# Row facts kept beside their rows, gather issued ahead of scatter, and seven experts' output weights loaded during the gated stage

**Trace summary.** How to read it: one execution, slowest core, us unless ns; L and a number is a source line. 1 busy time by engine, 2 the same in 40 slices (tenths; PEclk the granted TensorE clock), 3 DMA queues, 4 the chain that set the end, 5 groups by cost and what they waited for, 6 DMA issues and landing times. The chain is left out here.

```text
span 1292.2 us, 20798 instructions
## 1 busy us (share of the span) xinstructions
PE 975.8 (76%) x7684; PEld 712.6 (55%) x7684; DVE 639.5 (49%) x1202; ACT 447.3 (35%) x791; POOL 255.9 (20%) x310
## 2 busy tenths in 40 slices
PE   1059488829999942999986478888888755999886
PEld 1059466623444432988876144545555435988875
DVE  7976346659999861333322433444434254433231
ACT  0046233439888630222221133333332221322221
POOL 1500000000000001344442212212221102444431
PEclk9579788968999985999999578878888666999998
DMA  1000230000000069011110900000000063101110
GB/s 42 0 1 0 57 152 1 0 5 1 1 0 0 1 247 389 22 33 27 30 30 7 366 27 1 2 0 0 0 0 1 1 260 153 31 30 34 34 21 4
DMA packets 20767, 64.88 MB, mean 50 GB/s; under 512 B 7933, under 2 KB 12287, under 8 KB 15712
## 3 DMA queue, kind: packets, MB, share of 16 engines
q1 hardware_dynamic: 14400, 53.50, 10.7%
q0 software_dynamic: 6016, 10.47, 3.2%
q10 hardware_dynamic: 288, 0.07, 0.0%
HBM read 55.39 MB, written 10.45 MB: 51 GB/s over the span
## 5 line engine op out<-in xcount | busy, mean ns | idle before, releaser
L975 PE MATMUL gatec_s_ps<-gatec_e,gatec_diag 64*64 64x512 f32 x1024 | 119.1, 604 | 22.2 <-DVE gatec_diag L887 22.2
L938 ACT ACTIVATE gatec_e<-gatec_e 128x2048 f32<-128x2048 f32 x64 | 120.1, 1907 | 23.7 <-DVE gatec_e L879 23.1
L1422 ACT ACTIVATE moe1c_hid<-moe1c_h_ps,moe1c_wa 128x128 f32<-128x128 f32 x192 | 54.7, 368 | 166.8 <-PE moe1c_h_ps L1512 166.8
L1422 ACT ACTIVATE moe0c_hid<-moe0c_h_ps,moe0c_wa 128x128 f32<-128x128 f32 x184 | 52.4, 368 | 170.3 <-PE moe0c_h_ps L1512 170.3
L1512 PE MATMUL moe0c_h_ps<-moe0c_xt,moe0c_wa 128*128 128x128 f32 x736 | 91.7, 286 | 14.1 <-DMA moe_w_all<-f_w 13.5
L1512 PEld LDWEIGHTS moe0c_h_ps<-moe0c_xt,moe0c_wa 128*128 128x128 f32 x736 | 91.3, 202 | 15.8 <-issue 14.7
L451 PE MATMUL s4b_prod<-s4b_vd,s4b_cw 128*64 128x64 f32 x1024 | 60.9, 226 | 50.1 <-DVE s4b_cw L416 50.1
L1524 PE MATMUL moe1c_y_ps<-moe_w_all,moe1c_hid 128*128 x384 | 90.0, 389 | 8.4 <-ACT moe1c_hid L1422 4.9
L1751 DVE TENSOR_REDUCE attn_qk<-attn_s_ps 128x4 f32<-128x512 f32 x64 | 58.4, 955 | 74.4 <-PE attn_s_ps L1928 74.1
L1512 PEld LDWEIGHTS moe1c_h_ps<-moe1c_xt,moe1c_wa 128*128 128x128 f32 x768 | 91.8, 196 | 2.9 <-issue 1.8
L1512 PE MATMUL moe1c_h_ps<-moe1c_xt,moe1c_wa 128*128 128x128 f32 x768 | 92.2, 280 | 1.2 <-DVE moe1c_xt L1368 1.2
(11 more groups left out here) (425 smaller groups left out, 1666.5 us busy)
## 6 DMA issues: line engine op xcount, KB each, us to landing
moe_w_all<-f_w SPq DMA_DIRECT2D x17, 1024.0 KB, 26.6
tower_w_all<-f_w SPq DMA_DIRECT2D x9, 1028.0 KB, 16.8
moe_w_all<-f_w SPq DMA_DIRECT2D x8, 1028.0 KB, 14.9
gate_ab<-a_neg SPq DMA_DIRECT2D x1, 4096.0 KB, 12.3
rows<-tower_h SPq DMA_DIRECT2D x2, 2048.0 KB, 7.4
tower_h<-h_mid SPq DMA_DIRECT2D x1, 1536.0 KB, 10.6
moe_b_all<-f_b SPq DMA_DIRECT2D x1, 1152.0 KB, 11.7
s4a_xt<-x SPq DMA_DIRECT2D x1, 1024.0 KB, 5.4
```

What stands on the lines that cost most here:

```text
L938: nc.scalar.activation(part, part, ACT.Exp).then_inc(e_ready, 1)
L975: last = mm(s_ps[par][to, r, cols], lhs[of], rhs[of, cols], start=start, stop=stop)
L1422: nc.scalar.activation(hid[:, par, m], h_ps[par][:, m], gelu, bias=wa[:, par, DC * FF + m:DC * FF + m + 1]).then_inc(hid_ready, 1)
```

**Starting point.**

| What | Before |
|---|---|
| Median of the timed runs | 1289.04 us |
| The profiled execution's own time, and its span | 1294.7 us, 1292.2 us |
| Busy: PE, DVE, ACT, POOL | 975.8, 639.5, 447.3, 255.9 us |
| Mean granted TensorE clock | 0.864 |
| First and last scatter of moe0 (L1161) | 529.36 and 705.18 us |
| First and last scatter of moe1 (L1161) | 1097.63 and 1283.74 us |
| DMA traffic from 480 to 510 us | 405 to 419 GB/s, all 16 engines busy |
| First `from_row` of moe0 ready (L1343) | 481.07 us |
| First gather of moe1 (L1155) | 1072.43 us |
| Facts gather, median from issue to landing | 2.7 us |
| VectorE's wait for the facts gather at L1362 | 87.0 us in moe0, 98.5 us in moe1 |

**Computes.**

```python
# experts of layer 0 (t: 2048 x 256, E = 8, F = 1024)
logits = t @ switch_w + switch_b
route_prob = softmax(logits)
route_prob_max = max(route_prob); routes = argmax(route_prob)
for e in range(8):
    h = gelu(t @ w1[e] + b1[e])
    y = h @ w2[e] + b2[e]
    out = where(routes == e, y, out)
out = out * route_prob_max

# experts of layer 1: each row goes to its first choice, if that expert has fewer than cap rows,
# else to its second, else to the fallback (sw1, sb1, sw2, sb2)
h = gelu(xf @ w1[e] + b1[e])            # exact gelu
y = h @ w2[e] + b2[e]
```

**Change tried.** Three things are done.

1. The tile of rows gets four more columns, 260 instead of 256. The facts are written into them, the stored copy in DRAM has 260 columns as well, and one gather brings rows and facts. The store of the rows is issued by ScalarE once the facts are made, no longer by the sync engine at the start of the stage. The facts tensor, its store and its gather are gone.
2. GpSimd issues four gathers ahead instead of three, and inside the loop it waits for block j, gathers block j+4 and then scatters block j. Before, it gathered block j+3, waited for block j and scattered it, so that the gather of block j+4 came behind that scatter.
3. The two halves of the gated layer (`xc`, `sz`) lie interleaved in one tile, and as each pair of row tiles is used up in its last stage, the w2 of one of the first seven experts of moe0 is loaded over it. The eighth is loaded in moe0 as before, behind w1 and b2. TensorE waits for w2 only ahead of its first `down`.

Beside these, the sync engine clears the spent semaphores after its loads instead of ahead of them, and the constant tile of ones is made again in each expert stage.

```diff
@@ -38,6 +38,8 @@
 BLOCKS = NT + NE
+FW = 4
+EARLY = 7
 LN2_HI = 0.693359375
@@ -131,11 +133,12 @@
 
-    ones, strict_h, ones_h, slot_no, block_no, place, iota_e, rwc = tables
+    strict_h, ones_h, slot_no, block_no, place, iota_e, rwc = tables
     sb, ps, sem = memory(nc, C, "const")
...
     strict = sb("strict", [P, P])
+    ones = sb("ones", [P, P])
     slot_i = sb("slot_i", [P, P], I32)
@@ -531,13 +534,13 @@
 
-def gated_layer(nc, h, ident, w_in, conv_w, gamma, beta, gamma_col, beta_col, w_x, a_param, d_param, w_out, a_neg):
+def gated_layer(nc, h, ident, w_in, conv_w, gamma, beta, gamma_col, beta_col, w_x, a_param, d_param, w_out, a_neg,
+                room, next_w2, next_w2_all, next_w2_loaded):
 
...
         sb, ps, sem = memory(nc, ctx, "gate")
-        xc = sb("xc", [P, NT, DI])
-        sz = sb("sz", [P, NT, DI])
+        xc, sz = room[:, :, 0], room[:, :, 1]
         ab = sb("ab", [P, NA * DI])
@@ -861,6 +864,12 @@
 
+                @block.sync
+                def _(sp):
+                    for e_no in range(EARLY):
+                        sp.wait_ge(acc_ready, upto(2 * e_no + 1))
+                        sp.dma_start(next_w2_all[:, e_no].rearrange("p m d -> p (m d)"), next_w2[e_no]).then_inc(next_w2_loaded, 16)
+
                 @block.vector
@@ -1028,8 +1037,8 @@
 
-def experts(nc, h, ident, tables, stage, rw, rb, router_loaded, capacity, groups, w1, w2, b2, gelu,
-            rows, facts, result, y, y_stored, spent, early=None):
+def experts(nc, h_all, ident, tables, stage, rw, rb, router_loaded, capacity, groups, w1, w2, b2, gelu,
+            rows, result, y, y_stored, spent, w1_early=None, w2_early=None):
 
@@ -1040,24 +1049,23 @@
     Q = 4
-    FW = 4
-    ones, strict_h, ones_h, slot_no, block_no, place, iota_e, rwc = tables
+    h, fact = h_all[:, :, 0:DM], h_all[:, :, DM:DM + FW]
+    strict_h, ones_h, slot_no, block_no, place, iota_e, rwc = tables
     with ExitStack() as ctx:
         sb, ps, sem = memory(nc, ctx, stage)
-        w1_all = sb("w1_all", [P, G, WA]) if early is None else early[0]
-        w2_all = sb("w2_all", [P, G, FC, DM])
+        w1_all = sb("w1_all", [P, G, WA]) if w1_early is None else w1_early[0]
+        w2_all = sb("w2_all", [P, G, FC, DM]) if w2_early is None else w2_early[0]
         b2_all = sb("b2_all", [P, G, DM])
...
         to_row = sb("to_row", [P, NBLK], I32)
-        own_facts = sb("own_facts", [P, NBLK, FW])
         with ExitStack() as ctx2:
...
             lc = sb("lc", [P, Q, P])
+            ones = sb("ones", [P, P])
             six = sb("six", [P, NT, 6])
             s_sum, s_diff, s_var, s_root = (sb(n, [P, NT]) for n in ("sum_", "diff", "var", "root"))
-            fact = sb("fact", [P, NT, FW])
             logits = sb("logits", [P, NT, NE])
@@ -1089,7 +1097,7 @@
             wa = sb("wa", [P, 2, WA])
-            x = sb("x", [P, XB, DM])
+            x = sb("x", [P, XB, DM + FW])
             xn = sb("xn", [P, 2, DM])
@@ -1098,12 +1106,13 @@
         sb, ps, sem = memory(nc, ctx, stage + "s")
-        w2_loaded, rows_stored, facts_stored = (sem(n) for n in ("w2_loaded", "rows_stored", "facts_stored"))
-        w1_loaded = sem("w1_loaded") if early is None else early[1]
+        rows_stored, b2_loaded = sem("rows_stored"), sem("b2_loaded")
+        w1_loaded = sem("w1_loaded") if w1_early is None else w1_early[1]
+        w2_loaded = sem("w2_loaded") if w2_early is None else w2_early[1]
         cleared, means_done, centred, a_turned, a_copied, l_done, l_copied, lt_turned = (
             sem(n) for n in ("cleared", "means_done", "centred", "a_turned", "a_copied", "l_done", "l_copied", "lt_turned"))
-        chain, var_ready, root_ready, facts_ready, exped = (
-            sem(n) for n in ("chain", "var_ready", "root_ready", "facts_ready", "exped"))
+        chain, var_ready, root_ready, rows_ready, exped = (
+            sem(n) for n in ("chain", "var_ready", "root_ready", "rows_ready", "exped"))
         hot_ready, ranked, parted, slots_ready, ids_ready, ids_done, from_ready, owner_ready = (
@@ -1124,49 +1133,44 @@
             def _(sp):
-                for done_with in spent:
-                    sp.sem_clear(done_with)
-                sp.dma_start(rows.rearrange("(p t) d -> p t d", t=NT), h[:]).then_inc(rows_stored, 16)
-                if early is None:
+                if w1_early is None:
                     for e in range(G):
...
                 sp.dma_start(b2_all[:].rearrange("p e d -> p (e d)"),
-                             b2.rearrange("e d -> (e d)").partition_broadcast(P)).then_inc(w2_loaded, 16)
-                for e in range(G):
+                             b2.rearrange("e d -> (e d)").partition_broadcast(P)).then_inc(b2_loaded, 16)
+                for e in range(0 if w2_early is None else w2_early[2], G):
                     sp.dma_start(w2_all[:, e].rearrange("p m d -> p (m d)"), w2[e]).then_inc(w2_loaded, 16)
+                for done_with in spent:
+                    sp.sem_clear(done_with)
 
...
                 g = nc.gpsimd
+                g.memset(ones[:], 1.0).then_inc(cleared, 1)
                 for buf in scans:
...
                     g.memset(buf[:, NT], 0.0).then_inc(cleared, 1)
-                g.memset(fact[:], 0.0).then_inc(cleared, 1)
+                g.memset(fact, 0.0).then_inc(cleared, 1)
 
                 pool.wait_ge(rows_stored, 16)
-                pool.wait_ge(facts_stored, 16)
                 pool.wait_ge(from_ready, 1)
...
                 def gather(j):
-                    if j >= XB:
-                        pool.wait_ge(y_ready, j - XB + 1)
                     at = bass.IndirectOffsetOnAxis(ap=from_row[:, j:j + 1].bitcast(U32), axis=0)
                     nc.gpsimd.indirect_dma_start(x[:, j % XB], None, rows, at).then_inc(x_loaded[j % XB], 16)
-                    at = bass.IndirectOffsetOnAxis(ap=from_row[:, j:j + 1].bitcast(U32), axis=0)
-                    nc.gpsimd.indirect_dma_start(own_facts[:, j], None, facts, at).then_inc(x_loaded[j % XB], 16)
 
                 def scatter(j):
-                    pool.wait_ge(y_ready, j + 1)
                     nc.gpsimd.indirect_dma_start(
...
 
-                for j in range(XB - 1):
+                for j in range(XB):
                     gather(j)
                 for j in range(NBLK):
-                    if j + XB - 1 < NBLK:
-                        gather(j + XB - 1)
+                    pool.wait_ge(y_ready, j + 1)
+                    if j + XB < NBLK:
+                        gather(j + XB)
                     scatter(j)
@@ -1192,7 +1196,7 @@
                 settled()
-                dve.wait_ge(cleared, 6)
+                dve.wait_ge(cleared, 7)
                 mean, rstd = fact[:, :, 0], fact[:, :, 1]
@@ -1215,7 +1219,7 @@
                 if capacity is not None:
-                    dve.sem_inc(facts_ready, 1)
+                    dve.sem_inc(rows_ready, 1)
 
@@ -1266,7 +1270,7 @@
                     settled()
-                    v.reciprocal(fact[:, :, 2], prob[:]).then_inc(facts_ready, 1)
+                    v.reciprocal(fact[:, :, 2], prob[:]).then_inc(rows_ready, 1)
                     dve.wait_ge(ranked, 1)
@@ -1356,10 +1360,10 @@
                     v.tensor_copy(wa[:, par], w1_all[:, bass.ds(e, 1)].rearrange("p e n -> p (e n)")).then_inc(wa_ready, 1)
-                    dve.wait_ge(x_loaded[j % XB], 32 * (j // XB + 1))
+                    dve.wait_ge(x_loaded[j % XB], 16 * (j // XB + 1))
                     if j >= 2:
                         dve.wait_ge(x_turned, j - 1)
-                    v.tensor_scalar(xn[:, par], x[:, j % XB], own_facts[:, j, 0:1], own_facts[:, j, 1:2],
+                    v.tensor_scalar(xn[:, par], x[:, j % XB, 0:DM], x[:, j % XB, DM:DM + 1], x[:, j % XB, DM + 1:DM + 2],
                                     op0=ALU.subtract, op1=ALU.mult).then_inc(xn_ready, 1)
@@ -1376,14 +1380,14 @@
                     dve.wait_ge(y_summed, j + 1)
-                    scale = own_facts[:, j, 2:3] if capacity is None else 1.0
-                    v.scalar_tensor_tensor(y[:, par], y[:, par], scale, x[:, j % XB], op0=ALU.mult,
+                    scale = x[:, j % XB, DM + 2:DM + 3] if capacity is None else 1.0
+                    v.scalar_tensor_tensor(y[:, par], y[:, par], scale, x[:, j % XB, 0:DM], op0=ALU.mult,
                                            op1=ALU.add).then_inc(y_ready, 1)
...
                     turned_over(j)
-                dve.wait_ge(w2_loaded, 16 * (G + 1))
+                dve.wait_ge(b2_loaded, 16)
                 for j in range(NBLK):
@@ -1409,8 +1413,9 @@
                     nc.scalar.activation(work[:], work[:], ACT.Exp).then_inc(exped, 1)
-                act.wait_ge(facts_ready, 1)
-                act.dma_start(facts.rearrange("(p t) k -> p t k", t=NT), fact[:]).then_inc(facts_stored, 16)
+                act.wait_ge(rows_ready, 1)
+                act.dma_start(rows.rearrange("(p t) d -> p (t d)", t=NT),
```

(34 more changed lines are left out.)

**Effect.** The edit saved 5.2% of the run time.

The changed kernel took 1221.09 us (median of 4 runs, 1216.87 to 1225.76) against 1288.11 us for the kernel before (median of 4 runs). The ratio is 0.9484, with a 95% interval of 0.9434 to 0.9534. The profiled execution took 1225.76 us with a span of 1223.6 us, 68.6 us less than the span before.

What follows compares the result with a forecast made beforehand. It took moe0's wait for weights and the block loop's 8.06 us scatter-to-scatter chain as bounds. Gains 20 + 15 + 18 + 1.5 = 54.5, rounded to 52, gave 1237 us, 8 times in 10 between 1224 and 1255.

Steps and rivals of the forecast that it cites:

- The pace of the loop: Block loops of both expert stages: TensorE sets the pace, taken as 7.3 us a block instead of 7.99 and 8.09.
- a floor of 7.1 us a block: TensorE in the block loop: 141 matmuls in 20 us, with 50 to a block, allow 7.1 us a block.
- 33 us forecast: Gain of the two block loops: 15 us in moe0 over 22 steps and 18 us in moe1 over 23.
- the scatter and the facts gather, 3.3 us: Block loop: both leave the chain from scatter to scatter, about 3.3 us of its 8.06 us.
- The start of the first expert stage: Start of moe0: `up(1)` near 499 us at the full clock instead of 517.09 at the lower one, 20 us gained.
- The arithmetic of bytes: Weight loads at the start of moe0: about 12.5 MB left, 31 us at 405 GB/s, ending near 491 us.
- forecast near 485: Start of moe0: row store issued at 473.17 us, shares engines with w1, lands near 485; the first gather waits a little.
- forecast near 492: Start of moe0: `up(0)`, the first block's product with w1, was expected near 492 us.
- The risk named for a slower kernel: Seven megabytes of loads stretch the gated stage, and late row stores and gathers cost over 55 us: 1295 us; slower, chance 0.02.
- The first blocks of the second expert stage: Start of moe1: the first gather loses its facts part, 1.5 us gained.
- its sum of 54.5: Whole kernel: gains of 20 at the start, 15 and 18 in the loops, 1.5 at moe1's first gather, in us.
- for slower gathers at times: Whole kernel: allowance for occasionally slower gathers, rounding the summed gain from 54.5 down to 52 us.

**Why the prediction had the right causes and too small a gain.**

**Main cause.** The two block loops gave about 43 of the 68.6 us. Before, VectorE could not finish block j until it had normalised block j+3, whose gather GpSimd issued only behind the scatter of block j-1 and followed with a second gather for the facts: in the second expert stage 8.06 us a block, and 9.2 in the later blocks, against 7.24 us of work on TensorE. With the old loop put back (the facts gathered apart, from a packed copy, and each scatter ahead of the next gather) and all else left as changed, the kernel took 1271.83 us instead of 1221.09, and from first to last scatter 178.37 and 182.88 us instead of 154.63 and 161.9.

**The pace of the loop: right in kind, mis-sized.** The prediction read a floor of 7.1 us a block from a window in which TensorE was always busy, and then took 7.3, "a little above its floor", for which no row spoke. Measured from the first result to the last scatter, the average was 7.09 us in both stages (155.88 us for 22 steps, 163.15 for 23): 7.24 in the steady state, with shorter steps at the end, 3.45 the last. The average of before that it was compared with (7.99 and 8.09) had those short steps in it as well, so the new average had to have them too. That is 9.9 us of the miss: 33 us forecast, 42.9 measured. This step failed, and it is the largest term of the miss: with it right the sum comes to 1227 us, 6 us from the result, where the range reached 13 us below its forecast. The lower end of the range was missed by 2.9 us only, so the 4.2 us at the stages' ends (below) would have been enough as well.

The pace itself could be read before the change. The first blocks of the kernel before, gathered ahead, ran at TensorE's own pace (timeline, start, us):

```profile
523.81 3.62 PE L1524 MATMUL moe0c_y_ps<-moe_w_all,moe0c_hid 128*128 x16
...
531.06 3.62 PE L1524 MATMUL moe0c_y_ps<-moe_w_all,moe0c_hid 128*128 x16
...
538.30 3.62 PE L1524 MATMUL moe0c_y_ps<-moe_w_all,moe0c_hid 128*128 x16
```

That is 7.25 us from one `down` (a block's product with w2) to the next. Counting matmuls in a window reads low, as `up` (the product with w1) has 32 in about the time of the 16 of `down`: the same count on the changed kernel's row of 285 in 40 us gives 7.02, where the steps are 7.24.

**Both halves of the loop's change were counted as needed.** The prediction took the scatter and the facts gather, 3.3 us, out of the loop's chain. No run measures the 3.3 us, since the chain is no longer the limit, but only 0.8 to 2 us were needed to reach TensorE's pace. With the scatter first and one gather the kernel took 1222.04 us, and the loops were 155.31 and 162.54 us from first to last scatter, against 154.63 and 161.9 in the changed kernel. With two gathers and the scatter last they were 153.71 and 160.65 us (that kernel took 1246.26 us, as its facts store, in 16-byte pieces, held back the first gathers). Either alone is enough here, so their effects do not add. With the scatter first nothing is left over: in the later blocks VectorE waited 1.2 to 1.6 us for each gather, and the scatters came 7.5 to 8.2 us apart.

**The start of the first expert stage: 20 us forecast, 18.75 measured.** Three things share it. The kernel with all w2 loaded in the stage and the old place of TensorE's wait needed 65.25 us from the stage's start to its first result, against 69.62 before: 4.4 us. Of these, 3.5 are that w2 was there 53.8 us after the stage's start instead of 57.4: the sync engine issued the loads at once, 4.7 us sooner after the start, and cleared the semaphores afterwards. The other 0.9 us was not traced. Moving the wait behind `up(1)`, the second block's product with w1, gave 5.0 us (60.23), and the early loads 9.4 us (50.87). Some of the last two is the clock: before, TensorE idled for 13.5 us ahead of `up(1)`, with a granted clock of 0.50 (1.2 GHz) from 510 to 520 us, and took 6.67 us for it; kept busy, with a granted clock of 1.00 (2.4 GHz) from 500 to 510 us, it took 3.81. The arithmetic of bytes held within 3 us: by the DMA share the last load ended near 494 us, forecast near 491. The first gather came 4.5 us later than before, at 486.61 us behind the row store, forecast near 485. It took 6.8 us to land beside the last loads, and VectorE waited 2.1 us for it, so `up(0)` came at 495.25 us, forecast near 492. The Trainium skill, "DMA: Bandwidth & Descriptors", section "Queues, rings and completion order", says that each DMA engine takes turns between the queues it has work for. This trace agrees: the row store, issued at 473.20 us on ScalarE's queue, landed 13.1 us later and did not wait for the weight loads queued since 459.75 us, which went on until near 494; issued ahead of them it had taken 7.4 us.

**The risk named for a slower kernel did not come.** Seven loads of 1 MB beside the gated stage's work cost nothing that shows: the next stage began at 459.76 us, before at 459.74, and in executions of kernels with and without these loads that start lies between 456 and 461 us alike.

**What the sum left out.** The expert stages end faster without the facts gathers: from the last scatter to the end 6.61 us instead of 8.46, and 6.5 to 6.6 us in the three other kernels with a single gather, but 8.5 us in all three where the facts gather was put back. The traces show where: at the end of a stage GpSimd's sequencer runs a DRAIN, right ahead of the stage's last semaphores, and it took 3.98 us in the second expert stage of each kernel with 48 indirect transfers there, 5.95 us in each with 72, which is 83 ns a transfer in both. The first expert stage has the same saving: the first load of the next stage was issued 5.06 us after the last scatter instead of 6.93. That is most of the 2.3 us of this stretch, which also varied by 7 us between executions. The first blocks of the second expert stage gave 2.8 us, 1.5 forecast; this varied by 1.4 us between traces of kernels with the same code there. And the prediction took 2.5 us off its sum of 54.5 "for slower gathers at times". In the loops, from the fifth gather on, they took 2.7 to 4.2 us to land and were there 0.55 to 2.1 us before VectorE used them, so nothing was lost by them.

In sum: 9.9 us too little for the loops, 2.5 us rounded away, 1.3 us at the second stage's first blocks, 4.2 us at the ends of the stages, less 1.25 us too much at the start, are the 16.6 us between 52 and 68.6. The 68.6 us are those of the two spans; by the medians the gain is 67.0 us.

**What to carry to other kernels.**

Read the loop's period and the busiest engine's work per turn from the trace. Where they differ, as here 8.06 and 7.24 us, something else sets the pace, here a chain through three engines. It stopped being the limit as soon as either of two links was out; the second bought nothing but margin. So ask for each half of such a change what the other already gives. When the chain falls below the engine's work, take the engine's own pace, without a margin that no row shows, and put the same ragged first and last turns into both averages.

A wait placed one step earlier than its data is needed keeps the work ahead of that need out of the idle time: here `up(1)`, worth 5.0 us. The slow restart of TensorE behind the wait is paid at either place, here by 2.6 or 1.7 us. And a gather that carries its facts along also removes a store, whose shape can matter more than its size.

**What the runs showed of the hardware.**

A store of 32 KB in 2048 pieces of 16 bytes took 25.8 us in the first expert stage and 29.7 us in the second (27.7 is the middle) from issue to landing behind a 2 MB store on the same queue; the same 32 KB from a packed tile took 15.2 us there. In the kernel that was otherwise the same this was worth 18.6 us (1290.47 against 1271.83), as the first gather of each expert stage came 10.7 and 11.4 us later with it. The Trainium skill, "DMA: Bandwidth & Descriptors", section "Specifications", asks for at least 512 bytes to a transfer for the full rate. The direction agrees. The packed store is in 256-byte pieces, below that size too, and landed 2.55 us behind the 2 MB store ahead of it, so no run here shows where the bound lies.

GpSimd's issue of a scatter took at most 1.02 us in all 47 blocks of the changed kernel, in none of which VectorE's wide `wa` copy ran beside it. In the kernel before, the copy ran beside 34 of the 47 scatters, which took 1.65 us on average, and the other 13 took at most 1.02. That the copy is the cause was not tested by a run of its own. In the old loop the landing of the facts gather went from 2.2 to 3.4 us in the later blocks of the second expert stage, and in the changed kernel that of the row gather from 2.8 to 3.7 us. Why is open; it was not tried.

The DRAIN that ends an expert stage on GpSimd grew with the indirect transfers issued in the stage, 3.98 us for 48 and 5.95 us for 72, in all eight traces. Whether what is gathered, or only how many, counts was not tried.
